# Two GNN layers on one core: side steps of the closing part placed between the halves of a chunk, their copies one half later

## The chip, the cores and the metric

One NeuronCore of a Trainium2 chip. The metric is the device time of one execution in microseconds (us). Engines: TensorE (PE; its weight loads PEld), VectorE (DVE), ScalarE (ACT), GpSimd (POOL) and SyncE (SP), which here only issues DMAs.

## The reference

```python
def _L0_gnn_ref(A, X, W, b):                # S = 25 neighbours of lowest index
    scores = jnp.where(A != 0, -jnp.arange(N), -inf)
    vals, idx = jax.lax.top_k(scores, S)
    agg = max over the S gathered rows of X  # and 0 where degree <= S
    return relu(concat([X, agg]) @ W + b)

def _L1_gnn_ref(x, mask, W, a, bias):
    hidden = einsum('bni,oi->bno', x, W)
    attn = leaky_relu(attn1[:, :, None] + attn2[:, None, :], 0.2)
    attn = softmax(where(mask > 0, attn, attn - 1e12))
    return attn @ hidden + bias

h = relu(layernorm(x));  x = x + _L0_gnn_ref(adj, h, ...)
h = relu(layernorm(x));  x = x + _L1_gnn_ref(h, adj, ...)
```

x is 8 x 2048 x 256 (f32), adj is 8 x 2048 x 2048 (int32).

## The kernel before

The 16384 rows are cut into 32 quads of 512 rows (four tiles of 128), four quads to a batch. A loop over quads (`schedule`) does layer 0 for quad s and the attention of layer 1 for quad s - 4, on hand-ordered queues that meet through semaphores. What is left when the loop ends is written out by hand in the functions `last_quad` of ScalarE (line 658), VectorE (line 1055) and TensorE (line 1359): layer 0 of the last quad, its projection, and the attention of five quads.

The attention of a quad is a sum over 16 blocks of 128 columns. Two blocks are a chunk, one block is a **half** of a chunk. For half j TensorE needs `wgt`, made by ScalarE (`weights`, line 609, an exponential of the PSUM tile `pen`); `products` (line 1333) is eight matmuls into `acc`. ScalarE's `leaky` (line 604, through `task_part`) writes the rising part of half j + 2 into `pen`, and TensorE's `penalty` (line 1315) adds the row maxima and the non-edges to it: one matmul with `m_rows` (line 1319) and four with the masks (line 1321). In the closing part the halves belong to eight `TASKS`: task 0 is quad LAST - 4 with 8 chunks; tasks 1 to 3 are the first 6 chunks of the next three quads, whose sums `keep_part` (VectorE, line 1020) copies out of `acc`; the last quad is projected behind task 2 (`BEFORE_LAST`); tasks 4 to 6 are their last 2 chunks, joined by `join_parts` (line 1027); task 7 is the last quad with 8 chunks. A place (k, c) is chunk c of task k.

Between the halves other steps must be fitted in, which all use the one PSUM bank `bank1`:

- **Row scores** of task n (`row_scores`): TensorE spreads the diagonals that VectorE made (`row_setup`, line 965) over all partitions with one f32 product of 512 columns (two records); ScalarE copies the bank into `a1_rows`.
- **Row maxima** of task n (`row_maxima`): four transposes of `m_c`; ScalarE copies them into `m_rows` and tells VectorE through `rows_read` that it may start the next setup.
- **Layer 0** of tile t of the last quad (`layer0`, line 1254): four transposes of h and of the maximum over the gathered rows; ScalarE copies them (`cat_copy`, line 692) into `cat_t`; eight matmuls and a bias matmul write the product back to the same bank; VectorE's `residual0` (line 927) adds it to x.

`SCORES_AT`, `MAXIMA_AT` and `LAYER0_AT` (lines 84 to 86) give the chunk behind which each stands. In before, TensorE does the step behind a chunk's second half, and ScalarE waits for it and copies it right there, ahead of the next half's weights. VectorE's own order in the closing part is fixed: maxima scans (`largest...`), setups, tile maxima, residuals, and the copies out of `acc`, one behind the other. For tile 0, VectorE does the residual, then four scans of 1536 columns, then setup 1; for tile 2 it does two scans, the residual, two more scans, then setup 2.

Of the kernel before, what the change touches and what calls it, by code (L numbers as in the profile page):

```python
# [73 lines left out]
LAST = QUADS - 1  # L74
# [6 lines left out]
FINISHED = [LAST - 4, LAST - 3, LAST - 2, LAST - 1, LAST]  # L81

BEFORE_LAST = 2
SCORES_AT = {(0, 2): 1, (1, 4): 2, (2, 1): 3, (3, 1): 4, (3, 3): 5, (3, 5): 6, (4, 1): 7}
MAXIMA_AT = {(0, 2): 1, (1, 4): 2, (2, 2): 3, (3, 2): 4, (3, 4): 5, (4, 0): 6, (5, 0): 7}
LAYER0_AT = {(0, 0): 0, (0, 5): 1, (1, 3): 2, (2, 3): 3}
RESCALED_AT = {(3, 3): 0, (3, 5): 1, (4, 0): 2}

TASK_AT = [NJ // 2 * (LAST - 4) + sum(n for _, _, n in TASKS[:k]) for k in range(len(TASKS))]

# [53 lines left out]
def two_layers(nc, x, adj, w0, b0, w1, a1, bias1, consts, out, table, xmid, nmask):  # L144
# [6 lines left out]
    with ExitStack() as ctx:  # L151
# [99 lines left out]
        a1_rows = [a1_b[:, :], bits[:, :].bitcast(F32), key_f[:, 0:QR]]  # L251
        diag_last = nm_t[:, 1, QR:3 * QR].bitcast(F32)
        m_rows = [m_r[:, :], nm_t[0:3, 1, 0:QR], key2_b[0:3, 0:QR]]
# [287 lines left out]
        def _(act):  # L541
# [84 lines left out]
            def row_scores(to):  # L626
                act.wait_ge(b1_full, b1.next())
                nc.scalar.activation(to, bank1[:, :], ACT.Copy).then_inc(b1_free, 1)

            def row_maxima(to, read=lambda: None):  # L630
                act.wait_ge(b1_full, b1.next())
                read()
                nc.scalar.activation(to, bank1_b[0:3, 0:QR], ACT.Copy).then_inc(b1_free, 1)
# [4 lines left out]
            def task_setup(k):  # L638
                row_scores(a1_rows[k % 3])
                row_maxima(m_rows[k % 3], maxima_read)  # L640

            def task_part(k, i):
                rises = rise_last if k > 0 else a2_rise
                j = 2 * TASKS[k][1] + i
                leaky(2 * TASK_AT[k] + i, j, a1_rows[k % 3], rises)

            def task_starts(k, i):
                if i == 0:
                    act.wait_ge(b1_free, b1.n + 1)
                    if k == 1:  # L650
                        act.wait_ge(cols_made, 1)
                task_part(k, i)
# [5 lines left out]
            def last_quad():  # L658

                project(LAST - 1)  # L660
                hidden(LAST - 1)
                act.wait_ge(packed, 2 * QUADS)
                task_setup(0)
                task_starts(0, 0)
                task_starts(0, 1)
                for k in range(len(TASKS)):
                    a, first, count = TASKS[k]
                    for c in range(count):
                        for i in range(2):
                            weights(2 * (TASK_AT[k] + c) + i, 2 * (first + c) + i, slope_last if k > 0 else a2_slope)  # L670
                            if c + 1 < count:
                                task_part(k, 2 * (c + 1) + i)
                            elif k + 1 < len(TASKS) and k != BEFORE_LAST:
                                task_starts(k + 1, i)

                        if (k, c) in SCORES_AT:
                            row_scores(a1_rows[SCORES_AT[k, c] % 3])
                        if (k, c) in MAXIMA_AT:
                            row_maxima(m_rows[MAXIMA_AT[k, c] % 3], maxima_read)
                        if (k, c) in RESCALED_AT:  # L680
                            rescaling(RESCALED_AT[k, c])
                        if (k, c) in LAYER0_AT:
                            cat_copy()
                    if k == BEFORE_LAST:
                        project(LAST, x_q)
                        act.wait_ge(b1_free, b1.n + 1)
                        act.sem_inc(a2_made, 1)
                        task_starts(k + 1, 0)
                        task_starts(k + 1, 1)
                        hidden(LAST)  # L690

            def cat_copy():
                act.wait_ge(b1_full, b1.next())
                nc.scalar.activation(cat_t, bank1[:, :], ACT.Copy).then_inc(b1_free, 1)  # L694
# [513 lines left out]
        def _(pe):  # L1208
# [43 lines left out]
                mm.then_inc(packed, 1)  # L1252

            def layer0(s, t):

                if t == 0:
                    pe.wait_ge(h_in, 16 * (s + 1))
                pe.wait_ge(agg_made, T * s + t + 3)
                bank_free()
                b1.next()  # L1260
                for k in range(KC):
                    nc.tensor.transpose(bank1[:, k * P:(k + 1) * P], h_q[:, t, k * P:(k + 1) * P], ident)  # L1262
                for k in range(KC):
                    mm = nc.tensor.transpose(bank1[:, (KC + k) * P:(KC + k + 1) * P], agg[:, t % 2, k * P:(k + 1) * P],  # L1264
                                             ident)
                mm.then_inc(b1_full, 1)
                pe.wait_ge(b1_free, b1.n + 1)
                b2.next()
                for k in range(2 * KC):
                    nc.tensor.matmul(bank1[:, 0:C], cat_t[:, k * P:(k + 1) * P], w0_sb[:, k, :],  # L1270
                                     start=(k == 0), stop=False)
                nc.tensor.matmul(bank1[:, 0:C], ones_b[:, :], bias_rows[:, 0:C], start=False, stop=True  # L1272
                                 ).then_inc(b2_full, 1)
# [25 lines left out]
            def row_scores(n, diagonals):  # L1299

                pe.wait_ge(diag_made, n + 1)
                bank_free()
                b1.next()
                nc.tensor.matmul(bank1[:, :], ones_f[:, :], diagonals, start=True, stop=True).then_inc(b1_full, 1)

            def row_maxima(n):

                pe.wait_ge(m_made, n + 1)
                bank_free()
                b1.next()  # L1310
                for t in range(T):
                    mm = nc.tensor.transpose(bank1_b[0:3, t * P:(t + 1) * P], m_c[:, t, :], ident_b[:, :])
                mm.then_inc(b1_full, 1)
# [45 lines left out]
            def last_quad():  # L1359

                setups = LAST - 4

                def task_setup(k):
                    row_scores(setups + k, diag_last)
                    row_maxima(setups + k)

                def task_part(k, i):
                    penalty(2 * TASK_AT[k] + i, 2 * TASKS[k][1] + i, m_rows[k % 3], nm_of[TASKS[k][0]])

                def task_starts(k, i):  # L1370
                    if i == 0:
                        pe.wait_ge(b1_free, b1.n + 1)
                    task_part(k, i)

                project(LAST - 1)
                task_setup(0)
                task_starts(0, 0)
                task_starts(0, 1)
                for k in range(len(TASKS)):
                    a, first, count = TASKS[k]  # L1380
                    for c in range(count):
                        for i in range(2):
                            pe.wait_ge(wgt_made, 2 * (TASK_AT[k] + c) + i + 3)
                            if i == 0:
                                if (k, c) == (0, 0):
                                    pe.wait_ge(out_made, LAST - 3)
                                elif (k, c) == (BEFORE_LAST + 1, 0):
                                    pe.wait_ge(hid_made, QUADS)
                                elif c == 0:
                                    pe.wait_ge(acc_read, k)  # L1390
                            products(a, 2 * (first + c) + i, (c, i) == (0, 0), (c, i) == (count - 1, 1))
                            if c + 1 < count:
                                task_part(k, 2 * (c + 1) + i)
                            elif k + 1 < len(TASKS) and k != BEFORE_LAST:
                                task_starts(k + 1, i)

                        if (k, c) in SCORES_AT:
                            row_scores(setups + SCORES_AT[k, c], diag_last)
                        if (k, c) in MAXIMA_AT:
                            row_maxima(setups + MAXIMA_AT[k, c])  # L1400
                        if (k, c) in LAYER0_AT:
                            layer0(LAST, LAYER0_AT[k, c])
                    if k == BEFORE_LAST:
                        pe.wait_ge(acc_read, k + 1)
                        project(LAST, x_q, after=lambda: [task_starts(BEFORE_LAST + 1, i) for i in range(2)])
# [60 lines left out]
```

## Time and profile before

| | us |
|---|---|
| median of 3 runs | 4268.09 (4258.11 to 4269.52) |
| the profiled execution, its own time | 4274.35 |
| its span, first to last instruction | 4272.3 |
| POOL busy | 3071.6 (72%) |
| DVE busy | 2597.2 (61%) |
| PE busy | 2461.5 (58%) |
| ACT busy | 1564.7 (37%) |

Busy shares are means over the whole span; the loop and the closing part have different limits, so they are read by windows of time. The rows below give for each matmul, activation or vector instruction its start, its duration and, in square brackets, how long its engine had been idle before it and on whose work the wait ended.

### The profile page before, as it was taken

Reading aid. Unit: us, or ns where it says so; the run is one execution under the profiler, and the core shown is the slowest. Engines: PE = TensorE matmul, PEld = TensorE weight load, DVE = VectorE, ACT = ScalarE, POOL = GpSimd, SP = SyncE. Lnnn points to the kernel's source line nnn. Section 1 sums busy time; section 2 is a strip of 40 time slices with the busy share of each in tenths; the row PEclk is TensorE's granted clock in tenths of the full one; section 3 lists DMA queues with packets and bytes.
Section 4 is the critical chain, followed back from the end, with each engine's and each line's share of the span. In section 5 each row is a group of like instructions: output and inputs, shape, how many; then the busy total and the mean of one; then the engine's idle time right before and its main releaser. Section 6 shows DMA issues by size and latency. Waiting matters only on the chain. (4 is left out here: it accounts for less than half of the span.)

```text
span 4272.3 us, 38334 instructions
## 1 busy us (share of the span) xinstructions
PE 2461.5 (58%) x8788; PEld 1511.5 (35%) x8788; DVE 2597.2 (61%) x6757; ACT 1564.7 (37%) x1748; POOL 3071.6 (72%) x3204
## 2 busy tenths in 40 slices
PE   1322345666556566655566665656565556666788
PEld 0111123434333343433333333334343333433455
DVE  5554557565576666666666656666666665665643
ACT  3112233434433333444343443433343433344344
POOL 4777777777777777777777777777777777777710
PEclk6655567778777777777777877777777777777899
DMA  7455567777776777776777777677777767666520
GB/s 287 149 187 173 187 189 219 198 226 214 215 232 207 229 197 217 218 222 214 221 212 216 210 217 232 207 229 197 219 223 214 223 206 223 196 199 190 184 73 35
DMA packets 477228, 866.03 MB, mean 203 GB/s; under 512 B 308298, under 2 KB 309204, under 8 KB 456660
## 3 DMA queue, kind: packets, MB, share of 16 engines
q0 software_dynamic: 153600, 419.64, 35.1%
q1 hardware_dynamic: 305140, 378.64, 28.3%
q10 hardware_dynamic: 18432, 67.12, 4.1%
q8 instruction: 22, 0.36, 0.0%
q14 instruction: 34, 0.28, 0.0%
HBM read 690.98 MB, written 119.54 MB: 190 GB/s over the span
## 5 line engine op out<-in xcount | busy, mean ns | idle before, releaser
L531 POOL DMA_INDIRECT near<-table_dram,idx x3200 | 3071.4, 960 | 1012.6 <-issue 960.3
L1337 PE MATMUL acc<-hid,wgt 128*128 (+1 forms) x4096 | 1057.7, 406 | 78.8 <-ACT wgt L612 74.4
L919 DVE TENSOR_TENSOR highest<-near,highest 128x512 f32<-128x512 f32 x1280 | 889.6, 695 | 43.8
L1337 PEld LDWEIGHTS acc<-hid,wgt 128*128 128x128 f32 x4096 | 818.1, 203 | 220.4 <-issue 67.9
L916 DVE TENSOR_TENSOR highest<-near 128x512 f32<-128x512 f32 x128 | 89.7, 701 | 886.0 <-DMA near<-table_dram,idx 883.9
L576 ACT ACTIVATE nm_t<-adj_i,big_c 128x2048 bf16<-128x2048 int32 x128 | 502.0, 3949 | 6.9 <-DMA adj_i<-in_adj_dram 4.4
L606 ACT ACTIVATE pen<-a_b,a_rise 128x512 f32<-128x512 f32 x448 | 307.5, 690 | 380.6 <-DMA nm_c<-nm_q 362.6
L1270 PE MATMUL bank<-w_sb,h_t 128*128 128x256 f32 x1024 | 355.7, 507 | 150.9 <-ACT h_t L694 150.9
L612 ACT ACTIVATE wgt<-pen,a_slope 128x512 f32<-128x512 f32 x448 | 304.4, 680 | 319.4 <-PE pen L1330 286.2
L694 ACT ACTIVATE h_t<-bank 128x512 f32<-128x512 f32 x128 | 76.0, 594 | 852.8 <-PE bank L1264 852.8
L853 DVE MAX8 top<-key 128x8 f32<-128x256 f32 (+1 forms) x1024 | 351.6, 385 | 6.2 <-DVE x_q L935 0.8
L943 DVE CUSTOM_DVE_ANT_0 lin<-acc,nm_q 128x2048 bf16<-128x2048 f32 x108 | 247.4, 2291 | 163.1 <-ACT acc L715 160.2
L1329 PE MATMUL pen<-m_r,ones_b 3*128 3x512 bf16 x432 | 190.8, 442 | 258.7 <-ACT pen L606 251.9
L1279 PE MATMUL acc<-cst,wgt 128*128 128x128 f32 x248 | 61.0, 428 | 474.6 <-ACT wgt L587 474.6
L1270 PEld LDWEIGHTS bank<-w_sb,h_t 128*128 128x128 f32 x1024 | 244.9, 251 | 229.9 <-ACT h_t L694 188.3
L1262 PE MATMUL bank<-cst,h_q 128*128 128x128 f32 x256 | 64.1, 340 | 443.1 <-DVE agg L924 219.4
L859 DVE MATCH_REPLACE8 key<-top,key 128x256 f32<-128x256 f32 (+1 forms) x768 | 285.8, 380 | 0.0
L935 DVE SCALAR_TENSOR_TENSOR x_q<-bank,x_q 128x256 f32<-128x256 f32 x128 | 54.0, 422 | 327.5 <-PE bank L1272 319.8
L587 ACT ACTIVATE wgt<-x_q,shift,rstd 128x256 f32<-128x256 f32 x124 | 64.3, 588 | 486.3 <-DVE shift L803 486.3
L1279 PEld LDWEIGHTS acc<-cst,wgt 128*128 128x128 f32 x248 | 48.6, 223 | 480.9 <-ACT wgt L587 480.9
L1250 PE MATMUL bank<-nm_t,bit_w 128*128 128x512 bf16 x512 | 173.6, 497 | 70.9 <-ACT nm_t L576 54.4
L1262 PEld LDWEIGHTS bank<-cst,h_q 128*128 128x128 f32 x256 | 34.9, 167 | 478.4 <-issue 233.2
(151 smaller groups left out, 2336.4 us busy)
## 6 DMA issues: line engine op xcount, KB each, us to landing
adj_i<-in_adj_dram SPq DMA_DIRECT2D x128, 1024.0 KB
nmask_dram<-nm_t ACTq DMA_DIRECT2D x128, 512.0 KB
nm_q<-nmask_dram SPq DMA_DIRECT2D x29, 2048.0 KB, 8.5
near<-table_dram,idx POOLq DMA_INDIRECT x3200
h_q<-table_dram SPq DMA_DIRECT2D x32, 512.0 KB
x_q<-in_x_dram SPq DMA_DIRECT2D x32, 512.0 KB, 5.1
xmid_dram<-x_q SPq DMA_DIRECT2D x32, 512.0 KB, 4.2
o_q<-xmid_dram SPq DMA_DIRECT2D x32, 512.0 KB, 7.6
```

The lines of the kernel that those rows point to most:

```text
L531: pool.indirect_dma_start(out=near[:, t % 2, k, :], out_offset=None, in_=table, in_offset=bass.IndirectOffsetOnAxis(ap=idx[:, t, k:k + 1], ...
L576: nc.scalar.activation(nm_t[:, u, :].rearrange("p (q t r) -> p q t r", q=QB, t=T), by_tile, ACT.Relu, bias=BIG_B, scale=-BIG).then_inc(nm_ ...
L606: nc.scalar.activation(pen[:, j % 2, :], row, ACT.Relu, bias=rises[:, j:j + 1], scale=RISE).then_inc(lin_made, 1)
L612: nc.scalar.activation(wgt_part(j), pen[:, j % 2, :], ACT.Exp, bias=slopes[:, j:j + 1]).then_inc(wgt_made, 1)
L853: nc.vector.max(top[:, u, 8 * r:8 * r + 8], src[:, u, :]).then_inc(ix_step, 1)
L859: nc.vector.match_replace(src[:, u, :], top[:, u, 8 * r:8 * r + 8], src[:, u, :], PADKEY).then_inc(ix_step, 1)
L919: nc.vector.tensor_tensor(highest[:, :], pair(k), highest[:, :], ALU.max).then_inc(mx_step, 1)
L943: nc.vector.tensor_tensor_reduce(out=scratch, in0=scores, in1=non_edges[:, t, :], scale=1.0, scalar=-3.0e38, op0=ALU.subtract, op1=ALU.max ...
L1250: mm = nc.tensor.matmul(words, bit_w[:, k, :], members[:, :, k % T, :, k // T], start=(k == 0), stop=(k == GB - 1))
L1270: nc.tensor.matmul(bank1[:, 0:C], cat_t[:, k * P:(k + 1) * P], w0_sb[:, k, :], start=(k == 0), stop=False)
L1329: nc.tensor.matmul(pen[:, i, :], ones_b[:, :], m_r[:, :], start=False, stop=False, skip_group_check=True)
L1337: mm = nc.tensor.matmul(acc[:, t, 0:C + 1], wgt_part(j)[:, t * P:(t + 1) * P], hid[:, bass.ds(batch * NJ + j, 1), 0:C + 1].rearrange("p a ...
```

## The change

TensorE does a side step behind either half of a chunk: a place is now (k, c, i) with the half i. Layer 0 is split: `layer0_turned` (the transposes) and `layer0_product`; the product follows one half (for tile 3 too) behind the transposes. ScalarE remembers the place of the previous half and copies its step only after the current half's weights and the rising part of the half two further on. Row scores keep their places or move one half up (2, 6 and 7), maxima 1 moves one half back, maxima 3 to 7 move one or two halves up, the transposes of tiles 1 and 2 one half and of tile 3 two halves up. The third rescaling moves from (4, 0) to (4, 1).

```diff
-SCORES_AT = {(0, 2): 1, (1, 4): 2, (2, 1): 3, (3, 1): 4, (3, 3): 5, (3, 5): 6, (4, 1): 7}
-MAXIMA_AT = {(0, 2): 1, (1, 4): 2, (2, 2): 3, (3, 2): 4, (3, 4): 5, (4, 0): 6, (5, 0): 7}
-LAYER0_AT = {(0, 0): 0, (0, 5): 1, (1, 3): 2, (2, 3): 3}
-RESCALED_AT = {(3, 3): 0, (3, 5): 1, (4, 0): 2}
+SCORES_AT = {(0, 2, 1): 1, (1, 4, 0): 2, (2, 1, 1): 3, (3, 1, 1): 4, (3, 3, 1): 5, (3, 5, 0): 6, (4, 1, 0): 7}
+MAXIMA_AT = {(0, 3, 0): 1, (1, 4, 1): 2, (2, 2, 0): 3, (3, 2, 0): 4, (3, 4, 0): 5, (3, 5, 1): 6, (4, 1, 1): 7}
+TURNED_AT = {(0, 0, 1): 0, (0, 5, 0): 1, (1, 3, 0): 2, (2, 2, 1): 3}
+LAYER0_AT = {(0, 1, 0): 0, (0, 5, 1): 1, (1, 3, 1): 2, (2, 3, 0): 3}
+RESCALED_AT = {(3, 3): 0, (3, 5): 1, (4, 1): 2}
...
@@ ScalarE, last_quad, after weights and task_part of half (k, c, i)
-                        if (k, c) in SCORES_AT:
-                            row_scores(a1_rows[SCORES_AT[k, c] % 3])
-                        if (k, c) in MAXIMA_AT:
-                            row_maxima(m_rows[MAXIMA_AT[k, c] % 3], maxima_read)
+                            if place in SCORES_AT:
+                                row_scores(a1_rows[SCORES_AT[place] % 3])
+                            if place in MAXIMA_AT:
+                                row_maxima(m_rows[MAXIMA_AT[place] % 3], maxima_read)
+                            if place in TURNED_AT:
+                                cat_copy()
+                            place = (k, c, i)
                         if (k, c) in RESCALED_AT:
                             rescaling(RESCALED_AT[k, c])
-                        if (k, c) in LAYER0_AT:
-                            cat_copy()
...
@@ TensorE
             def layer0(s, t):
+                layer0_turned(s, t)
+                layer0_product(s, t)
...
@@ TensorE, last_quad, after products and task_part of half (k, c, i)
-                        if (k, c) in SCORES_AT:
-                            row_scores(setups + SCORES_AT[k, c], diag_last)
-                        if (k, c) in MAXIMA_AT:
-                            row_maxima(setups + MAXIMA_AT[k, c])
-                        if (k, c) in LAYER0_AT:
-                            layer0(LAST, LAYER0_AT[k, c])
+                            if (k, c, i) in LAYER0_AT:
+                                layer0_product(LAST, LAYER0_AT[k, c, i])
+                            if (k, c, i) in SCORES_AT:
+                                row_scores(setups + SCORES_AT[k, c, i], diag_last)
+                            if (k, c, i) in MAXIMA_AT:
+                                row_maxima(setups + MAXIMA_AT[k, c, i])
+                            if (k, c, i) in TURNED_AT:
+                                layer0_turned(LAST, TURNED_AT[k, c, i])
```

## Rows read from the trace of the kernel before

**Rows 1.** Busy time by window, us: PE, PEld, DVE, ACT, POOL; granted clock, DMA share, GB/s

```profile
3700.00:3750.00 50.00, 23.61 (x81) 15.13 (x79) 38.62 (x99) 16.22 (x14) 37.80 (x41) 0.70 0.71 216
...
4150.00:4200.00 50.00, 41.93 (x208) 27.59 (x206) 22.36 (x67) 21.66 (x37) 0.00 (x0) 0.97 0.00 1
```

**Rows 2.** The chain of waits, in order of time (start, us): one half

```profile
4236.91 1.79 PE acc L1337 x8
4238.70 0.32 PE pen L1319
4239.02 0.33 PE pen L1321 x4
```

**Rows 3.** Timeline of TensorE around scores 4 and maxima 4 (start, us)

```profile
4157.01 1.08 PE L1304 MATMUL bank<-nm_t,ones_f 128*128 128x512 f32 x2
4159.35 2.00 PE L1337 MATMUL acc<-hid,wgt 128*128 128x257 f32 x8 [1.26 <-ACT wgt L612]
...
4164.36 0.39 PE L1312 MATMUL bank<-ident_b,m_c 128*3 128x128 bf16 x4
4166.08 2.85 PE L1337 MATMUL acc<-hid,wgt 128*128 128x257 f32 x8 [1.33 <-ACT wgt L612]
```

**Rows 4.** Timeline of ScalarE at scores 4: the copy, then the weights

```profile
4158.12 0.60 ACT L628 ACTIVATE bits<-bank 128x512 f32<-128x512 f32 x1 [4.31 <-PE bank L1304]
4158.62 0.68 ACT L612 ACTIVATE wgt<-pen,slope_last 128x512 f32<-128x512 f32 x1
```

**Rows 5.** Timeline of TensorE at layer 0 of tile 2 (task 1)

```profile
4071.34 0.39 PE L1262 MATMUL bank<-cst,h_q 128*128 128x128 f32 x2
4071.57 0.38 PE L1264 MATMUL bank<-cst,agg 128*128 128x128 f32 x2
4072.64 1.99 PE L1270 MATMUL bank<-w_sb,h_t 128*128 128x256 f32 x8 [0.69 <-ACT h_t L694]
...
4074.77 2.00 PE L1337 MATMUL acc<-hid,wgt 128*128 128x257 f32 x8
```

**Rows 6.** Timeline of TensorE: layer 0 of tile 0, scores 1, half behind maxima 1

```profile
4002.41 0.39 PE L1262 MATMUL bank<-cst,h_q 128*128 128x128 f32 x2
...
4015.63 1.08 PE L1304 MATMUL bank<-nm_t,ones_f 128*128 128x512 f32 x2
...
4019.15 2.70 PE L1337 MATMUL acc<-hid,wgt 128*128 128x257 f32 x8 [1.33 <-ACT wgt L612]
```

**Rows 7.** Timeline of VectorE: residual 0, diagonals 1, maximum 2's last step, residual 2

```profile
4006.04 0.43 DVE L935 SCALAR_TENSOR_TENSOR x_q<-bank,x_q 128x256 f32<-128x256 f32 x1 [8.60 <-PE bank L1272]
...
4014.47 0.69 DVE L978 TENSOR_TENSOR nm_t<-cst,a_p 128x512 f32<-128x512 f32 x1
...
4062.21 0.42 DVE L924 TENSOR_TENSOR agg<-agg,highest 128x256 f32<-128x256 f32 x1
...
4074.95 0.42 DVE L935 SCALAR_TENSOR_TENSOR x_q<-bank,x_q 128x256 f32<-128x256 f32 x1 [8.85 <-PE bank L1272]
```

**Rows 8.** Timeline of TensorE: scores 2 and the half behind maxima 2

```profile
4080.39 1.12 PE L1304 MATMUL bank<-nm_t,ones_f 128*128 128x512 f32 x2 [0.53 <-DVE nm_t L978]
...
4083.96 2.66 PE L1337 MATMUL acc<-hid,wgt 128*128 128x257 f32 x8 [1.33 <-ACT wgt L612]
```

**Rows 9.** Window behind maxima 4, columns as in rows 1: the granted clock

```profile
4166.00:4173.00 7.00, 6.92 (x27) 4.58 (x28) 6.55 (x21) 2.02 (x4) 0.00 (x0) 0.76 0.00 0
```

**Rows 10.** Timeline of VectorE: start of setup 5, diagonals of setup 6

```profile
4164.90 0.17 DVE L967 COPY a_c<-hid 128x4 f32<-128x4 f32 x1 [13.60 <-ACTq L636]
...
4181.04 0.69 DVE L978 TENSOR_TENSOR nm_t<-cst,a_p 128x512 f32<-128x512 f32 x1
```

**Rows 11.** Timeline of TensorE: starts of tasks 2, 6 and 7; idle before them

```profile
4091.52 1.97 PE L1337 MATMUL acc<-hid,wgt 128*128 128x257 f32 x8 [0.90 <-ACT wgt L612]
...
4216.46 1.97 PE L1337 MATMUL acc<-hid,wgt 128*128 128x257 f32 x8 [1.46 <-DVE nm_c L1041]
...
4227.84 3.11 PE L1337 MATMUL acc<-hid,wgt 128*128 128x257 f32 x8 [1.46 <-DVE lin L1041]
```

More of the change, by code:

```diff
@@ L665, in last_quad @@
                 task_starts(0, 1)
+                place = None
                 for k in range(len(TASKS)):
@@ L1254, in layer0, with layer0_turned @@
             def layer0(s, t):
+                layer0_turned(s, t)
+                layer0_product(s, t)
+            def layer0_turned(s, t):
                 if t == 0:
@@ L1266, in layer0, with layer0_product @@
                 mm.then_inc(b1_full, 1)
+            def layer0_product(s, t):
                 pe.wait_ge(b1_free, b1.n + 1)
```

## Prediction

> **What bounds the kernel now.** I read the windows first: the reader is to see two regimes. In the steady loop (3700 to 3750 us stands for it) GpSimd's gathers are busy for 37.80 of 50 us and nearly back to back, TensorE for 23.61; in the closing part (4150 to 4200) GpSimd is done and TensorE is busy for 41.93 of 50, with VectorE at 22.36 and ScalarE at 21.66 [rows 1]. The change touches the closing part alone, which runs on TensorE from about 3996 us to 4267 us. Then the chain of waits: undisturbed, a half of a chunk is eight products in 1.79 us, one maxima matmul in 0.32 and four non-edge matmuls in 0.33, 2.44 us in all, and nothing but TensorE stands on it [rows 2]. ScalarE's weights of a half (0.68, the rising part alike) [rows 4] fit beside it. So every idle stretch of TensorE in the closing part that no other chain imposes is time of the kernel.
>
> Then the TensorE timeline around the added steps. Row scores (S) occupy 1.08 us and are followed by 1.26 us of idle "until ScalarE wgt"; row maxima (M) occupy 0.39 and are followed by 1.33 [rows 3]. ScalarE's rows say why: it waited 4.31 us for the bank, copied it, and only then made the weights that the next products need (4158.62) [rows 4]. Those weights could have been made while the previous half's products ran: their penalty was ready, only the order of ScalarE's queue held them. Layer 0 of a tile (L) is turned in 2 x 0.23 us, TensorE idles 0.69 for the copy, then runs the product, 3.43 us from start to start of the next products [rows 5].
>
> **The change, part by part.** What a step would cost without the wait: the turned tile 0.46; the product 4074.77 - 4072.64 = 2.13; S between 0.90 and 1.08. For S I take 0.90: its two records have 2 x 512 columns, the eight of the products 8 x 257 in 1.79, so half of that [rows 2, 3]; the other end is 1.08, seven times 0.18 = 1.3 us in all. For M I take 0.33, as the four matmuls of the same width in the chain [rows 2], with 0.39 as the other end (0.4 us in all).
>
> Under the new order ScalarE copies a step one half after TensorE made it, behind the weights of that half (made already) and the next rising part. The copy begins when the step is done, ends 0.5 later, and the weights of the half after it 0.7 later still; TensorE works 2.44 us meanwhile, so 1.2 us of slack cover both and nothing waits. The price if that cover were gone is the old wait back.
>
> Gains per step: S: 2.34 - 0.90 = 1.44 (S3, S4, S5, S7 have 2.34 to 2.44 from start to next products; one stands); M: 1.72 + 0.09 of offset - 0.33 = 1.4 to 1.5 (M3 to M7 alike); L: 3.43 - 0.46 - 2.13 = 0.84 [rows 3, 5]. Four L, seven S and seven M at full price would give 24 us. Not all of it is to be had:
>
> *Task 0.* L0 saves 0.84, but its product moves one half later, and with it the residual on VectorE, which stands ahead of the four maxima scans and the diagonals of S1. In before the residual starts at 4006.04, the diagonals end at 4014.47 + 0.69, and S1 starts at 4015.63 with hardly a wait [rows 6, 7]. After, the product ends at 4002.41 + 0.46 + 2.44 + 2.13 = 4007.44, the residual starts at 4007.64, the diagonals are there at 4016.8, and TensorE is ready at 4007.44 + 3 x 2.44 = 4014.8: **a new wait of 2.1 us**. S1 comes 1.2 later than before; from S1 to the half that followed M1, 4019.15 - 4015.63 = 3.52 becomes 0.90 + 0.33 = 1.23. Net 1.1. L1 adds 0.84: 1.9.
>
> *Task 1.* L2 adds 0.84 (its features are ready at 4062.6 [rows 7], its turned step is due about 4067), so its residual comes 2.8 earlier than 4074.95. S2 hangs on the same VectorE chain, 4080.39 - 4074.95 = 5.44 us behind the residual, but only one half (2.44) now lies between: **a new wait of about 3.2 us**. From S2 to (1, 5) the old 3.57 becomes 0.90 + 2.44 + 0.33 = 3.7, so nothing is won there [rows 7, 8]. Sum 2.7.
>
> *Task 2.* S3 1.45, M3 1.5, L3 0.84: sum 6.5. S3's diagonals follow the keeping copy by some 2 us and S3 comes four halves later; tile 3's maximum follows on and ends about 4.5 us ahead of its new place. The projection of the last quad between tasks 2 and 3 keeps its own chain.
>
> *Tasks 3 to 5.* S4 1.45, M4 1.4, S5 1.5, M5 1.4: 5.75. The low-clock stretch behind M4 goes with its waits: 7.00 us at a mean of 0.76 of the full clock, so 0.24 x 7.00 = 1.7 [rows 9]. S6 moves one half earlier, and its diagonals are tied to the reading of M4: VectorE starts on setup 5 at 4164.90, 0.54 after M4, and the diagonals of setup 6 end at 4181.04 + 0.69, so S6 is possible 17.4 us after M4 [rows 3, 10]. TensorE arrives 0.33 + 0.90 + 0.33 + 6 x 2.44 = 16.2 after it: a new wait of 1.2. Between tasks 3 and 4 VectorE must copy acc out; in before this hid behind S6, now it shows its 0.90 (as at task 2) [rows 11]. S6: 2.43 - (1.2 + 0.90 + 0.90) = -0.6. M6 lies inside that gap: +1.8. S7 0.90 plus the join's 1.46 of idle, which it hid before [rows 11], against 2.35: nothing. M7 inside the join's gap: +1.8. Sum of these tasks 5.75 + 1.7 - 0.6 + 1.8 + 1.8 = 10.4. Tasks 6 and 7 are as before.
>
> Sum: 6.5 + 10.4 = **16.9 us**. The profiled execution took 4274.35 (span 4272.3), so it would be 4257.5; the median shown is 6.3 below that execution, and the prediction is made against the median: 4268.09 - 16.9 = 4251.2. What hides the rescaling moved from (4, 0) to (4, 1): a 0.2 us activation in ScalarE's slack, needed first by the join at the end of task 4; beyond that it would cost its 0.2. The DMAs keep their order; the masks loaded behind tile 3's maximum are issued earlier. Nothing in the steady loop changes but that one function of TensorE is split in two with the same instructions.
>
> **The rule weighed.** The trace: eight stretches of the closing part fall to the lower level of the clock (1.2 of 2.4 GHz) behind 1.3 to 2.1 us of TensorE idle, while ten like idles left it up; the one behind M4, which stands, costs 1.7 us [rows 9]. [...] The sum above keeps the falls behind S1/M1 and S2/M2 as they were (each was there) and adds none at S6.
>
> **The rivals.**
> A. *The clock falls at the new places too* (behind S6, and at the joins of tasks 4 and 5, where 1.46 us of idle now stand bare): up to three falls of 1.7, gain 12 to 15, time 4253 to 4256. For: behind 1.46 us of idle at 4227.84 eight products took 3.11 us; against: behind the same 1.46 at 4216.46 they took 1.97 [rows 11]. The opposite case, that the falls behind S1 and S2 go, gives 16.9 + 3.4 = 20.3, time 4248. [...]
> B. *VectorE's setups set the pace.* Its chain is shown at S1, S2 and S6 (2.1, 3.2, 1.2 us of waits counted). If also M's readings, which move setups, come late, or residuals queue behind scans, another 6 to 10 us go: gain 7 to 11, time 4257 to 4261. Against: VectorE waited 13.60 us for the reading of M4 with its scans done [rows 10].
> C. *The change doesn't do what it says*: the weights still wait, because the copy, now behind a rising part, ends later than 2.44 us after the step. Gain under 5, time 4263 to 4268. Against: 0.5 + 0.7 us is all that stands in line.
> D. *Slower.* The new order puts S ahead of a half whose weights are ready; wherever the diagonals are late, that half now waits too. Each setup late by x costs x instead of x less one half. At the 9.2 us (S1), 5.4 (S2) and 17.4 (S6) chains as read this costs 6.5 us; it decides if the chains are longer by 16.9 us together, say all seven setups by 2.5. Time then 4268 to 4275. Nothing in the rows speaks for it.
>
> **How the numbers follow.** Forecast 0.62 (gain 14 to 21), A's low side 0.16, B 0.11, C 0.06, D 0.05. This kernel's measurement tells about 0.3% from no change, 12.8 us. Faster by more: the forecast (0.61) and half of A (0.08), 0.69; slower 0.04; the rest 0.27. The three runs shown spread over 11 us, and the range must hold that as well: 4241 (gain 20.8 and 6 of scatter) to 4263 (gain 11 and 6 of scatter).
>
> **What would show it.** Right: no idle of 1.3 behind S3, S4, S5, M3 to M5; 0 instead of 0.69 ahead of the four products of layer 0; waits ahead of S1 of 2.1, S2 3.2 and S6 1.2 us, released by VectorE; gaps of 0.6 to 1.2 at the starts of tasks 4 and 5 beside their M; the project of the last quad some 6.5 us earlier, the end of TensorE's work some 17 us earlier. Wrong: idle "until ScalarE wgt" that stays in tasks 3 to 5, a wait for the last gathers in task 2, or a steady loop that itself takes another time.

## The result

| | us |
|---|---|
| before, median of 6 runs | 4263.47 (4258.11 to 4269.52) |
| changed kernel, median of 6 runs | 4247.58 (4239.95 to 4253.11) |
| ratio | 0.9964, 95% interval 0.9952 to 0.9976 |
| span of the profiled executions, before and after | 4272.3 and 4251.0 |

15.9 us less by the medians; forecast were 16.9, from the first three runs of before (4268.09) to 4251.2. Two further groups of runs of the changed kernel gave 0.9951 (0.9937 to 0.9964, 21.1 us between the medians) and 0.9961 (0.9947 to 0.9975, 15.0 us). One run of before in the second group took 5256.84 us, a slow run, and no ratio contains it. The profiled pair is 21.2 us apart in its own times (4274.35 and 4253.11), which is more than the first medians say; most of that is explained below.

TensorE's timeline after, around scores 4 and maxima 4 (start us, duration, in brackets the idle before); it answers to [rows 3]:

```profile
4146.49 1.08 PE L1312 MATMUL bank<-nm_t,ones_f 128*128 128x512 f32 x2
4147.40 1.90 PE L1345 MATMUL acc<-hid,wgt 128*128 128x257 f32 x8
...
4149.88 0.39 PE L1320 MATMUL bank<-ident_b,m_c 128*3 128x128 bf16 x4
4150.19 2.00 PE L1345 MATMUL acc<-hid,wgt 128*128 128x257 f32 x8
```

The products follow 0.91 us behind the scores where they took 2.34, and 0.31 behind the maxima where they took 1.72; no bracket stands on either. ScalarE's timeline of the same place (answers to [rows 4]):

```profile
4147.60 0.60 ACT L629 ACTIVATE bits<-bank 128x512 f32<-128x512 f32 x1 [1.88 <-PE bank L1312]
4148.10 0.68 ACT L613 ACTIVATE wgt<-pen,slope_last 128x512 f32<-128x512 f32 x1
...
4150.38 0.59 ACT L634 ACTIVATE nm_t<-bank 3x512 bf16<-3x512 bf16 x1 [0.88 <-PE bank L1320]
```

The copy still waits for TensorE, 1.88 us, and the weights still follow it. But they are now the weights of the next but one half: made by 4148.78, needed at 4150.19, 1.4 us of slack. Layer 0 (answers to [rows 5]):

```profile
4068.80 0.39 PE L1268 MATMUL bank<-cst,h_q 128*128 128x128 f32 x2
4069.02 0.38 PE L1270 MATMUL bank<-cst,agg 128*128 128x128 f32 x2
4069.24 1.90 PE L1345 MATMUL acc<-hid,wgt 128*128 128x257 f32 x8
...
4071.62 1.95 PE L1278 MATMUL bank<-w_sb,h_t 128*128 128x256 f32 x8
```

0.44 us for the transposes, and no idle ahead of the product. And the new waits, at scores 1, 2 and 6 and the starts of tasks 4 and 5, with the starts of tasks 6 and 7, whose 1.46 us stand in before too (answers to [rows 6], [rows 8] and [rows 11]):

```profile
4020.26 1.13 PE L1312 MATMUL bank<-nm_t,ones_f 128*128 128x512 f32 x2 [1.79 <-DVE nm_t L980]
...
4079.40 1.12 PE L1312 MATMUL bank<-nm_t,ones_f 128*128 128x512 f32 x2 [3.04 <-DVE nm_t L980]
4080.36 1.90 PE L1345 MATMUL acc<-hid,wgt 128*128 128x257 f32 x8
...
4167.27 1.12 PE L1312 MATMUL bank<-nm_t,ones_f 128*128 128x512 f32 x2 [0.94 <-DVE nm_t L980]
...
4171.61 1.97 PE L1345 MATMUL acc<-hid,wgt 128*128 128x257 f32 x8 [0.52 <-DVE lin L1027]
...
4183.85 1.97 PE L1345 MATMUL acc<-hid,wgt 128*128 128x257 f32 x8 [1.14 <-DVE x_ln L1043]
...
4195.23 1.97 PE L1345 MATMUL acc<-hid,wgt 128*128 128x257 f32 x8 [1.46 <-DVE nm_c L1043]
...
4206.62 2.82 PE L1345 MATMUL acc<-hid,wgt 128*128 128x257 f32 x8 [1.46 <-DVE lin L1043]
```

Why the profiled pair differs by more: I measure the **closing part** from TensorE's first products of task 0 to VectorE's last reciprocal, and the **clock's loss** in it as the sum of one minus the granted clock over windows of 1 us. A **fall** is a stretch at the lower of the two levels (0.50 in a 1 us window). Two windows of 7 us of the changed kernel (columns as in [rows 1]): the first begins in the last 0.4 us of the 3.04 us of idle ahead of scores 2 and shows no fall, the second is the start of task 7 and shows one:

```profile
4079.00:4086.00 7.00, 6.60 (x34) 4.44 (x35) 6.69 (x14) 3.83 (x7) 5.52 (x5) 1.00 0.26 76
4206.00:4213.00 7.00, 6.38 (x25) 4.24 (x26) 2.23 (x7) 2.05 (x3) 0.00 (x0) 0.76 0.31 114
```

| profile | closing part | falls | clock's loss | closing less loss |
|---|---|---|---|---|
| before (the one of the rows) | 271.4 | 8 | 15.4 | 256.0 |
| before, three more | 265.3, 265.7, 265.1 | 5, 5, 5 | 8.5 each | 256.8, 257.2, 256.6 |
| changed | 246.5, 246.5, 246.4 | 3, 3, 3 | 5.1 each | 241.4, 241.3, 241.3 |
| only_layer0 | 266.5 | 5 | 11.9 | 254.6 |
| only_scores_maxima | 251.1 | 5 | 8.5 | 242.5 |
| no_lag | 277.4 | 5 | 15.4 | 262.1 |
| copy_in_32 | 254.3 | 4 | 6.8 | 247.5 |
| dve_order | 242.0 | 3 | 5.1 | 236.9 |
| dve_turned | 243.8 | 5 | 8.5 | 235.3 |

The last column repeats within 1.2 us for one kernel; the clock's loss does not. The order of the queues is worth 256.6 - 241.3 = 15.3 us (14.6 to 15.9, by the profile of before that is taken), and the clock gives back 3.4 us against the three alike profiles of before and 10.3 against the one of the rows. Another part of the scatter between runs lies ahead of the closing part, which starts between 3984.8 and 3999.5 us in these profiles, whatever the kernel.

### The profile page after: what moved, and what is told of

Read it like the earlier page. It is cut to its first block and busy times, and to the rows that moved or that the text cites. A ratio compares the mean times of both kernels' runs of the same rounds, so it can differ in the third digit from the quotient of the medians.

```text
span 4251.0 us, 38334 instructions
## 1 busy us (share of the span) xinstructions
PE 2433.3 (57%) x8788; PEld 1499.0 (35%) x8788; DVE 2598.2 (61%) x6757; ACT 1565.3 (37%) x1748; POOL 3076.5 (72%) x3204
## 5 line engine op out<-in xcount | busy, mean ns | idle before, releaser
L1345 PE MATMUL acc<-hid,wgt 128*128 (+1 forms) x4096 | 1043.9, 402 | 64.9 <-ACT wgt L613 57.6
```

The source lines that it names most:

```text
L1345: mm = nc.tensor.matmul(acc[:, t, 0:C + 1], wgt_part(j)[:, t * P:(t + 1) * P], hid[:, bass.ds(batch * NJ + j, 1), 0:C + 1].rearrange("p a ...
```

## The experiments

**The changed kernel again, and before again.** No edit. The three further profiles of before carry their own expectations.

> The changed kernel once more. In the profiles on hand the closing part, from the first products of task 0 to the last reciprocal, takes 271.4 us before and 246.5 after, 24.9 less where 16.9 was forecast, while the medians differ by 15.9. Theory 1 (clock): the order of the queues gives 17 us and the rest of the profiled difference is falls of TensorE's clock that went with the idles; then the closing part here is 246 to 250 and the waits ahead of scores 1, 2 and 6 are again 1.8, 3.0 and 0.9 us. Theory 2 (chance): the falls vary from execution to execution, and this one shows as many as before, closing 253 to 256.

> The kernel before, one more profile. In the first profile its closing part took 271.4 us, with 8 falls of TensorE's clock that lost 15.4 us (the sum over 1 us windows of one minus the granted clock); the changed kernel's two profiles have 246.5 and 246.4 with 3 falls and 5.1 us lost. If the falls belong to the order of the queues: again 7 or 8 falls, 14 to 16 us lost, closing 269 to 272. If they are chance: another number, down to 3, and a closing part down to 262 us.

> The kernel before, a third profile, on how much the falls of the clock scatter: the first two have 8 and 5 falls, closing parts of 271.4 and 265.3 us, and agree within 0.8 us once the clock's loss is taken off (256.0 and 256.8). Theory (the number of falls is chance within a band, what the queues order is not): 4 to 8 falls, closing part less the loss again 255.5 to 257.5 us.

> The kernel before, a fourth profile, as the third: 4 to 8 falls, and 255.5 to 257.5 us once the loss is taken off. If both have 7 or more, the changed kernel's 3 save some 7 to 10 us by the clock alone; if both have 5, some 3.4 us.

The changed kernel repeated itself to 0.1 us, falls included. Before did not: its falls are 8, 5, 5 and 5, so of "falls belong to the order" and "falls are chance" neither is shown to be wholly true. The less-loss figures of the two last ones, 257.2 and 256.6, lie in the expected 255.5 to 257.5. In all three profiles of the changed kernel the falls stand at the same distances from the start of the closing part (0, 51 and 208 us), in before's four they differ; so the three equal counts may say less than three independent ones would. The profile that the prediction rests on had the most falls of all. A second profile of before would have been a better base for the forecast of the profiled time than any refinement of its terms.

**Layer 0 alone.** The places and the late copy for layer 0 only:

```diff
+SCORES_AT = {(0, 2, 1): 1, (1, 4, 1): 2, (2, 1, 1): 3, (3, 1, 1): 4, (3, 3, 1): 5, (3, 5, 1): 6, (4, 1, 1): 7}
+MAXIMA_AT = {(0, 2, 1): 1, (1, 4, 1): 2, (2, 2, 1): 3, (3, 2, 1): 4, (3, 4, 1): 5, (4, 0, 1): 6, (5, 0, 1): 7}
+TURNED_AT = {(0, 0, 1): 0, (0, 5, 0): 1, (1, 3, 0): 2, (2, 3, 0): 3}
+LAYER0_AT = {(0, 1, 0): 0, (0, 5, 1): 1, (1, 3, 1): 2, (2, 3, 1): 3}
+RESCALED_AT = {(3, 3): 0, (3, 5): 1, (4, 0): 2}
...
@@ ScalarE: layer 0 one half late, scores and maxima at once
+                            if place in TURNED_AT:
+                                cat_copy()
+                            place = (k, c, i)
                             if place in SCORES_AT:
...
-                            if place in TURNED_AT:
-                                cat_copy()
-                            place = (k, c, i)
```

> Only layer 0 is split and copied one half later; scores and maxima stand and are copied as in before. Theory (ScalarE's order, with VectorE's chains behind it): the 0.69 us ahead of the product of layer 0 is gone four times (0.84 each), but the residual of tile 0 comes one half later and scores 1 some 1.2 us later, so the closing part is 1 to 2 us shorter than before's, the time unchanged within what can be told. Rival (each wait removed is time won): 3.4 us shorter, with no new wait ahead of scores 1.

Ratio to before 0.9999 (0.9990 to 1.0008). Closing less loss 254.6: 1.4 to 2.6 below before's. TensorE at scores 1 there:

```profile
4005.31 1.12 PE L1312 MATMUL bank<-nm_t,ones_f 128*128 128x512 f32 x2 [1.79 <-DVE nm_t L980]
4007.17 0.38 PE L1320 MATMUL bank<-ident_b,m_c 128*3 128x128 bf16 x4 [0.73 <-DVE m_c L1001]
4008.88 3.79 PE L1345 MATMUL acc<-hid,wgt 128*128 128x257 f32 x8 [1.33 <-ACT wgt L613]
```

Four idles of 0.69 are gone and one of 1.79, which before didn't have, stands in their place: the later residual, as the theory has it. The idle at the start of task 2 also grew, from 0.90 to 1.49 us. The rival, 3.4 us and no new wait, fell.

**Scores and maxima alone.** Layer 0 whole and copied at once, the rest as changed:

```diff
+LAYER0_AT = {(0, 0, 1): 0, (0, 5, 1): 1, (1, 3, 1): 2, (2, 3, 1): 3}
-                            if place in TURNED_AT:
-                                cat_copy()
                             place = (k, c, i)
+                            if place in LAYER0_AT:
+                                cat_copy()
```

> Scores and maxima as in the changed kernel, layer 0 whole behind the second half and copied at once as in before. Theory: task 0 gains 2.3 us, task 1 nothing (scores 2 waits about 3 us for VectorE), task 2 3.0, tasks 3 to 5 10.4: closing part 16 us shorter than before's plus what the clock gives back, so within 2 us of the changed kernel's; scores 1 waits under 0.5 us. Rival (the split of layer 0 carries its 3.4 us): 3.4 us longer than the changed kernel's.

Ratio 0.9962 (0.9948 to 0.9976). Closing less loss 242.5, 1.2 above the changed kernel's and 14.1 below before's; scores 1 has no wait, scores 2 has 2.96, and the clock fell behind it (the window, columns as in [rows 1]):

```profile
4067.87 1.13 PE L1311 MATMUL bank<-nm_t,ones_f 128*128 128x512 f32 x2 [2.96 <-DVE nm_t L979]
```

```profile
4067.00:4074.00 7.00, 6.13 (x22) 3.89 (x23) 6.66 (x15) 2.42 (x5) 5.54 (x5) 0.76 0.27 75
```

As it took, its closing part of 251.1 us is 4.6 longer than the changed kernel's, where within 2 was expected: 3.4 of that are two more falls. So nearly the whole gain is that of scores and maxima. The split of layer 0 adds 1.2 us in these profiles, no more than the scatter of before's last column: it takes away 2.8 us of idle and brings the 1.79 ahead of scores 1.

**The places without the lag.** ScalarE remembers the present half, not the previous one:

```diff
+                            place = (k, c, i)
                             if place in SCORES_AT:
...
-                            place = (k, c, i)
```

> TensorE's places as in the changed kernel, but ScalarE copies a step at once, ahead of the next half's weights. Theory (the order of ScalarE's queue is the cause): the idle until the weights comes back behind nearly every step, 1.2 to 1.4 us each, layer 0's included (it had only 0.7 before); closing part 265 to 273 us, the time that of before within 6 us. Rival (the places between the halves are the cause): closing part under 258 us.

Ratio 1.0028 (1.0018 to 1.0038): 0.3% slower than before. TensorE and ScalarE at scores 4 and maxima 4:

```profile
4157.83 1.08 PE L1312 MATMUL bank<-nm_t,ones_f 128*128 128x512 f32 x2
4160.17 2.00 PE L1345 MATMUL acc<-hid,wgt 128*128 128x257 f32 x8 [1.26 <-ACT wgt L613]
...
4162.75 0.39 PE L1320 MATMUL bank<-ident_b,m_c 128*3 128x128 bf16 x4
```

```profile
4158.94 0.60 ACT L629 ACTIVATE bits<-bank 128x512 f32<-128x512 f32 x1 [4.31 <-PE bank L1312]
4159.44 0.68 ACT L613 ACTIVATE wgt<-pen,slope_last 128x512 f32<-128x512 f32 x1
```

The idle of 1.26 us and the 4.31 us wait ahead of the copy are those of before, to the hundredth. The mechanism is as I had it, the size was off: I expected 265 to 273 us and a time within 6 us of before's; the closing part took 277.4 (262.1 less loss, 5.5 more than before) and the time was 9.9 us longer. The places alone cost time, since the waits for VectorE ahead of scores 1 and 2 (1.79 and 2.97) are there and those for the weights come on top (1.26 behind each), and layer 0's transposes are followed by 1.26 us of idle where they had 0.69. The late copy, the **lag**, is what turns the loss of 5.5 us into a gain of 15.3: 262.1 - 241.3 = 20.8 us between two kernels that differ in the place of one line. No run has the lag with the old places throughout, so what the new places add under the lag is not shown.

**How late may a copy be.** ScalarE's copies of scores and maxima cut into 32 pieces of 16 columns:

```diff
-                nc.scalar.activation(to, bank1[:, :], ACT.Copy).then_inc(b1_free, 1)
+                for i in range(32):
+                    ins = nc.scalar.activation(to[:, i * w:(i + 1) * w], bank1[:, i * w:(i + 1) * w], ACT.Copy)
+                ins.then_inc(b1_free, 1)
```

> The changed kernel with ScalarE's copies of row scores and row maxima cut into 32 pieces of 16 columns each, some 2.5 to 3 us longer per step. Theory (a copy may end about 1.2 us later before the next but one half must wait for its weights): 1.2 to 2 us of idle until the weights behind each step that no other wait covers, 10 to 12 of 14, closing part 12 to 25 us longer. Rival (the copies are off the path altogether once they come late): under 3 us.

One profile: closing 254.3, less loss 247.5, 6.2 above the changed kernel's; neither the theory's 12 to 25 nor the rival's under 3. ScalarE, then TensorE, at scores 4 and maxima 4:

```profile
4141.26 2.56 ACT L631 ACTIVATE bits<-bank 128x16 f32<-128x16 f32 x32 [1.88 <-PE bank L1318]
4143.30 1.09 ACT L613 ACTIVATE wgt<-pen,slope_last 128x512 f32<-128x512 f32 x1
...
4145.05 2.12 ACT L639 ACTIVATE nm_t<-bank 3x16 bf16<-3x16 bf16 x32
```

```profile
4141.06 1.90 PE L1351 MATMUL acc<-hid,wgt 128*128 128x257 f32 x8
...
4143.92 0.38 PE L1326 MATMUL bank<-ident_b,m_c 128*3 128x128 bf16 x4 [0.31 <-issue]
4144.44 2.00 PE L1351 MATMUL acc<-hid,wgt 128*128 128x257 f32 x8
...
4147.79 2.00 PE L1351 MATMUL acc<-hid,wgt 128*128 128x257 f32 x8 [0.70 <-ACT wgt L613]
```

From the copy's start to the weights' start it is 2.04 us instead of 0.50: pieces issue every 0.06 us. The copy itself takes 2.56 instead of 0.60, and the weights end 3.13 behind its start (4144.39) instead of 1.18 (4148.78 in the changed kernel), so they come 1.95 us later, not 2.5 to 3. Against the 1.4 us of slack read above, that leaves 0.5, and the products that need them start 0.6 later than they did: 3.38 us behind the products before them (4141.06 to 4144.44), where it was 2.79. Of that, 0.31 stands ahead of the maxima. The profile names no releaser for it; the maxima start 0.10 behind the end of the copy (4143.82), and they write the bank that it reads, so I take it for the wait until the bank is free, which is argued and not shown. Behind the maxima it is 0.70, since their copy, from 4145.05, follows late on the first one. That fits the slack: 1.95 us more is too much by about half a us.

**VectorE's order.** Theory: the waits ahead of scores 1, 2 and 6 are scans standing in front of setups.

```diff
                 maximum(LAST, 0)
-                residual0(LAST, 0, LAST)
...
                 largest_known(first, range(T), as_n)
+                residual0(LAST, 0, LAST)
                 setup(1, as_n, nmax=nmax_p[:, 0, :])
...
-                largest_known(first + 1, (0, 1), as_n)
+                largest_known(first + 1, range(T), as_n)
                 residual0(LAST, 2, LAST)
-                largest_known(first + 1, (2, 3), as_n)
...
-                largest_whole(LAST, range(T), as_n)
+                largest_whole(LAST, range(3), as_n)
                 setup(6, as_n)
                 distance(2)
+                as_n = Count()
+                largest_whole(LAST, (3,), as_n)
                 keep_part(3)
-                setup(7, Count())
+                setup(7, as_n)
```

> The changed kernel as the yardstick of this group: closing part 246.5 us, waits of 1.8, 3.0 and 0.9 us ahead of scores 1, 2 and 6.

> The changed kernel, and VectorE does the scans of quads LAST - 3 and LAST - 2 ahead of the residuals of tiles 0 and 2, and the last of the four scans of the last quad behind setup 6. Theory (the waits ahead of scores 1, 2 and 6 are VectorE's chains): these waits of 1.8, 3.0 and 0.9 us go, the closing part is 5.7 us shorter, 240 to 241.5 us, the time 4 to 7 us below the changed kernel's. Rival (something else is just behind, or the clock takes it back): less than 2.5 us.

dve_order 4234.93 us (ratio to before 0.9937, 0.9924 to 0.9951), the changed kernel beside it 4246.39. By the medians that is 11.5 us, where 4 to 7 were expected; the closing part explains 4.4 of it. Of the two profiled executions the changed kernel's also starts its closing part 4.9 us later, and why is open. All three waits are gone; closing part 242.0 where 240 to 241.5 was expected, 4.4 shorter and not 5.7, with three falls in both. What is missing is mainly two new waits, for the maxima of tiles 1 and 3 over the gathered rows, which TensorE now reaches first:

```profile
4020.67 0.44 PE L1269 MATMUL bank<-cst,h_q 128*128 128x128 f32 x2 [0.23 <-DVE agg L926]
...
4088.92 0.44 PE L1269 MATMUL bank<-cst,h_q 128*128 128x128 f32 x2 [1.45 <-DVE agg L926]
```

The last step moves layer 0 of tiles 1 and 3 one half later:

```diff
-TURNED_AT = {(0, 0, 1): 0, (0, 5, 0): 1, (1, 3, 0): 2, (2, 2, 1): 3}
-LAYER0_AT = {(0, 1, 0): 0, (0, 5, 1): 1, (1, 3, 1): 2, (2, 3, 0): 3}
+TURNED_AT = {(0, 0, 1): 0, (0, 5, 1): 1, (1, 3, 0): 2, (2, 3, 0): 3}
+LAYER0_AT = {(0, 1, 0): 0, (0, 6, 0): 1, (1, 3, 1): 2, (2, 3, 1): 3}
```

> The kernel of dve_order, and layer 0 of tiles 1 and 3 stands one half later, both its steps. There the new order of VectorE left 0.23 and 1.45 us of waits for the maxima of tiles 1 and 3 in front of TensorE. Theory: both go, nothing else moves, closing part 240.4 us where the clock falls three times as there (242.0), time 4230 to 4236. Rival: the residual of tile 3, now later, holds up the last quad's projection, closing part not under 242 us.

Less loss, it is 235.3, 1.6 below dve_order: both waits went as expected, for one of 0.40 ahead of scores 2. But the clock fell five times and took 3.4 us back, so the closing part as it took is 243.8. That is the number of the rival (not under 242) without its cause: the waits in the last quad's projection are those of dve_order (1.39, 1.11, 1.64). The time, 4238.14 us (0.9940, 0.9927 to 0.9954), lies above the 4230 to 4236 expected and can't be told from dve_order's. I would keep dve_order, on the runs.

## Why the prediction was right

**By its terms.** A step's price without the wait: scores 0.90 forecast, 0.91 measured; maxima 0.33 and 0.31; layer 0's transposes 0.46 and 0.44. The new waits: scores 1 2.1 and 1.79, scores 2 3.2 and 3.04, scores 6 1.2 and 0.94, all released by VectorE's diagonals, as said. The gaps between tasks: task 4 was to show 0.90 with M6 inside, 0.52 is left; task 5 1.46 with M7 inside, 1.14 is left. Both are what the forecast took away, less the 0.3 of the maxima. The waits came out 0.2 to 0.3 us shorter: at scores 1, for one, layer 0's product ended 0.1 sooner, and from the residual's start to the end of the diagonals VectorE took 9.04 us, not the 9.12 of before. One gap went the other way: at the start of task 2 VectorE was still scanning, and the idle is 1.32 where the forecast kept 0.90:

```profile
4089.55 1.97 PE L1345 MATMUL acc<-hid,wgt 128*128 128x257 f32 x8 [1.32 <-DVE x_ln L1027]
```

**By its sum.** The order of the queues was forecast at 16.9 - 1.7 = 15.2 us and is 15.3, or 14.6 by the profiled pair alone. That the first medians came within 1 us of the forecast is in part luck: with the clock the profiles say 15.3 + 3.4 = 18.7, and the three groups of runs gave 15.9, 21.1 and 15.0. The forecast time, 4251.2, was also counted from a median that lay 4.6 us above that of the six runs. In the profiled pair, up to the projection 9.5 us went where 6.5 was said, in it 3.1 where nothing was, behind it 12.3 where 10.4 was. The excess is the clock's: before had two falls more ahead of the projection (3.4 us), one inside it that is twice as long as the others (3.4) and two more behind it (3.4), some 10.3 us in all, of which the sum had 1.7. Without them it is 6.1 for 6.5, -0.3 for 0 and 8.9 for 8.7. The long one, a window of before in the projection:

```profile
4135.00:4144.00 9.00, 8.94 (x29) 4.83 (x26) 1.60 (x7) 0.02 (x1) 0.00 (x0) 0.62 0.00 0
```

**What was mis-sized: the clock.** The sum kept the falls behind scores 1 and 2, and took one away, 1.7 us. In the changed kernel neither wait is followed by a fall, not even 3.04 us of idle, as its window shows at 1.00. That is the opposite case named within rival A. In only_scores_maxima, though, a fall did follow the 2.96 us at the same place, and in before the falls come and go between executions: the one of before_look2 has none behind maxima 1 and 2. Rival A itself had up to three more falls, behind scores 6 and at the joins of tasks 4 and 5; none of them came, and in all there were fewer: 3 against 5 to 8. The Trainium skill, "TensorE: Matmul & The Clock Gate", section "Why this matters for your kernels", warns of long idle stretches between bursts of matmuls, behind which the clock falls. The trace agrees in part at most: 3.04 us left the clock at 1.00 and 1.46 us was followed by 0.76. The same page of the Trainium skill, section "A second HAM failure mode: psum-queue depth-cycling", says the other thing, that frequent short idles between groups of matmuls make the clock go up and down; the count here, 3 falls with 14 waits of TensorE in the closing part against 5 to 8 with 28, is on its side. That the count of waits is the cause is argued, not shown: dve_turned has fewer waits than the changed kernel and had 5 falls.

**The other rivals.** B (VectorE sets the pace) is real where it was counted and, beyond that, in the 0.4 us at the start of task 2; dve_order shows what it was worth, 4.4 us, not 6 to 10 more. C (the weights wait nonetheless) fell: no idle until the weights is left but those at the starts of tasks 0 and 3 (0.19 and 1.70), which before has too, and copy_in_32 shows that weights 1.95 us later do wait. D (slower) has its mechanism in no_lag: with the places and without the lag the kernel is 10 us slower than before by its median (4273.44 against 4263.5), so the point on which the change stands is ScalarE's order; the places without it lose.

**The slack.** I gave 1.2 us; it is 1.4 at scores 4.

## What to carry to other kernels

Where an in-order engine waits for a side step and then makes what the busy engine needs next, move the side step behind that work by one period; moving the steps on the busy engine without that lost 5.5 us here. Work the moved steps' own chains out, each from the row of the step that feeds it: here they were 5.8 us of new waits, and reordering VectorE's queue gave 4.4 back. And take the clock from more than one profile before pricing it, since a single one held 7 us that the next three did not.

## What the hardware showed that I had not expected

TensorE's clock fell to its lower level behind 1.46 us of idle and stayed up behind 3.04 us in one and the same execution. The same kernel, before, had 5, 5, 5 and 8 falls in four executions, the changed one 3, 3 and 3. The loss comes in steps of 1.7 us: 5.1, 6.8, 8.5, 11.9 and 15.4 in the table above. And a ScalarE activation of 16 columns is issued every 0.06 us: 32 of them take 2.56 us where one of 512 columns takes 0.60, so cutting a copy in 32 made it only 1.96 us longer.
